# Reordering the shared expert's products at the end of a macaron block: all gate and up products first, then all down products in two PSUM banks

## Chip, cores and metric

One Trainium2 chip, one core of it. The metric is the device time of one execution in microseconds (us), lower is better. The kernel before took 842.03 us, the median of 3 runs (841.02 to 842.08).

## What is computed

The input is x, 8 batches of 256 tokens with 256 features. Three residual layers follow each other: half a mixture-of-experts layer, attention, and half a second mixture-of-experts layer with the same weights. The change touches only the end of the second mixture layer, cut to this:

```python
x = x + 0.5 * ffn(layernorm(x))
# ffn(flat):
#   each token goes to K=4 of E=64 experts (HID=64), weighted; expert e: (silu(xWg[e]) * (xWu[e])) Wd[e]
#   out  = sum of the 4 weighted expert rows of a token
#   hs   = silu(flat @ Sg) * (flat @ Su)        # shared expert, width 512
#   out += hs @ Sd
```

## The kernel before

All of x stays in SBUF as W["x"], 128 partitions by 8 batches by 2 row tiles by 256 features, and the result is added into it in place. The last phase is `last_ffn_phase`. The shared expert (class `Shared`) works in rounds, one per batch b. A round takes the columns of the normalised batch (transposed by TensorE, split by ScalarE into a high part in `act_hi` and by VectorE into a low part in `dve_lo`) and does, in two halves of two 128-wide chunks each:

- `pe_gate_up`: 24 matmuls of 128x256 into two PSUM banks of `ps_gu`;
- `act_tanh` on ScalarE (L467), then `dve_hidden` on VectorE (L474 and L478), which writes the hidden values to SBUF;
- `pe_down` (L487): products of the hidden values with `shared_down` into the bank `ps_y`, counted in the trace as 8 matmul instructions a half;
- after both halves, `dve_add` (L494) on VectorE: x of that batch plus a quarter of `ps_y`.

Batches 0 to 3 (EARLY = 4) are done ahead of the experts, batches 4 to 7 behind them. Before the change, the TensorE order behind the experts is for each batch b: gate and up of half 0; transposes of batch b + 1; down of batch b - 1, half 1 (not for batch 4); gate and up of half 1; down of half 0. One down of half 1 stands at the very end. `ps_y` and the hidden buffer exist once, so `pe_down` of half 0 waits until `dve_add` of the batch before has read `ps_y` (`x_added`), and `dve_hidden` waits for the down product that last read the same half of the hidden buffer (`down_psum`).

The routed rows come back in another way. GpSimd scatters the experts' results to the tensor `routed` in HBM. When that has landed, SyncE issues eight transfers of 1 MB (L1610), one per batch, that bring the four expert rows of every token into the SBUF space of the expert weights (`gathered`), each with a semaphore of its own (`gather_dma[b]`). The VectorE function `routed(b)` waits for its transfer, then does three additions (L1702: four rows to two; L1704: two to one; L1706: into x) with a drain behind each. SyncE waits for each of them in order (`combined`) and writes that batch to the output (L1615).

The VectorE order behind the experts is written out by hand: for each batch b `dve_hidden` half 0, `dve_add` of b - 1 (not for batch 4), `dve_lo` of b + 1, `dve_hidden` half 1, and then the `routed` calls that the table AFTER names; at the end `dve_add(7)`, `routed(6)`, `routed(7)`. Each engine runs its queue strictly in the order written. ScalarE's order is per batch: tanh of half 0, high part of the columns of b + 1, tanh of half 1, normalisation of batch b + 2.

```python
AFTER = {4: (), 5: (0, 1), 6: (2, 3), 7: (4, 5)}
for b in range(EARLY, NB):
    round_(b, b % 2, close=lambda: [routed(r) for r in AFTER[b]])
shared.dve_add(dve, LAST)
for b in range(SUMMED, NB):   # SUMMED = 6
    routed(b)
```

## Time and profile before

The profiled execution took 842.29 us. Its first to last instruction (the span) is 840.5 us; the other 1.79 us lie around it. All times in traces are counted from the start of the span.

| | value |
|---|---|
| median of 3 runs | 842.03 us |
| profiled execution / its span | 842.29 us / 840.5 us |
| TensorE (PE) busy | 778.3 us, 93% |
| VectorE (DVE) busy | 600.8 us, 71% |
| ScalarE (ACT) busy | 520.7 us, 62% |
| GpSimd (POOL) busy | 345.5 us, 41% |
| first gate and up product of batch 4 | 788.62 us |
| last operation on VectorE (L1706, batch 7) starts | 837.34 us |

The busy shares are means over the whole kernel. For a change in one stage the stretch of that stage has to be read by itself, here from 788.62 us to the end.

### The profile page before, as it was taken

The numbers are of one execution on the slowest core, as the hardware profiler recorded it, in microseconds if no ns is written. First come the engines' busy times: TensorE is split into PE (matmuls) and PEld (weight loads), VectorE is DVE, ScalarE is ACT, GpSimd is POOL, SyncE is SP. The second block draws the span as 40 slices with busy tenths as digits, with TensorE's granted clock in tenths as the row PEclk, the third lists the DMA queues.
The fourth block names the chain that finished last, engine by engine and source line by source line (L and its number), as shares of the span: only waits on it lengthen the run. The fifth ranks groups of instructions, "written<-read, shape, count | busy, mean of one in ns | idle before, by whom it ended". The sixth has DMA issues, their size and how long they took to land. (4 is left out here: it accounts for less than half of the span.)

```text
span 840.5 us, 19615 instructions
## 1 busy us (share of the span) xinstructions
PE 778.3 (93%) x6713; PEld 733.5 (87%) x6713; DVE 600.8 (71%) x1589; ACT 520.7 (62%) x1410; POOL 345.5 (41%) x479
## 2 busy tenths in 40 slices
PE   2997899977999999999999999999999979999894
PEld 1896788967999999999999999999999979988793
DVE  5675443566877888888888888888887865545477
ACT  3552354326877977877877877877877763245420
POOL 3777761327630364364364454454104004336500
PEclk9999999999999999999999999999999999999998
DMA  8670698535920011001000100100000009945392
GB/s 287 224 275 3 196 345 278 185 94 171 361 88 1 21 32 54 26 27 48 27 25 32 32 21 22 37 16 17 2 1 11 1 1 317 310 134 164 114 389 77
DMA packets 86195, 93.85 MB, mean 112 GB/s; under 512 B 6824, under 2 KB 78634, under 8 KB 85906
## 3 DMA queue, kind: packets, MB, share of 16 engines
q1 hardware_dynamic: 76688, 72.30, 26.3%
q0 software_dynamic: 9216, 20.17, 7.4%
q8 instruction: 55, 0.90, 0.4%
q14 instruction: 42, 0.34, 0.1%
q10 hardware_dynamic: 194, 0.14, 0.1%
HBM read 63.84 MB, written 38.34 MB: 122 GB/s over the span
## 5 line engine op out<-in xcount | busy, mean ns | idle before, releaser
L2087 ACT ACTIVATE attn_prob<-attn_ps_s,attn_neg_max 128x256 f32<-128x256 f32 x256 | 119.1, 473 | 24.6 <-DVE attn_neg_max L2188 24.3
L425 POOL DMA_INDIRECT slot_x<-all_route_xn,all_scatter_at x64 | 63.3, 989 | 113.5 <-DVE all_route_xn L416 95.8
L2108 ACT ACTIVATE attn_ot_hi<-attn_ps_o,all_bias 128x256 fp32r<-128x256 f32 x128 | 60.8, 475 | 63.7 <-PE attn_ps_o L62 63.0
L2193 DVE TENSOR_TENSOR attn_prob_t_lo<-attn_ps_pt,attn_prob_t_hi 128x512 fp32r<-128x512 f32 x128 | 87.3, 682 | 0.6 <-ACT attn_prob_t_hi L2095 0.5
L2188 DVE TENSOR_REDUCE attn_neg_max<-attn_ps_s 128x2 f32<-128x512 f32 x128 | 86.7, 678 | 0.0
L2214 DVE SCALAR_TENSOR_TENSOR attn_ot_lo<-attn_ps_o,all_bias,attn_ot_hi 128x256 fp32r<-128x256 f32 x128 | 61.3, 479 | 27.4 <-ACT attn_ot_hi L2108 26.0
L1984 PE MATMUL attn_ps_pt<-all_ident,attn_prob 128*128 128x128 f32 x512 | 77.3, 274 | 3.4 <-DVE attn_prob L2209 2.7
L2010 PE MATMUL attn_ps_y<-all_wo_hi,attn_ot_lo 128*128 128x256 f32 x256 | 75.6, 296 | 3.1 <-DVE attn_ot_lo L2214 3.0
L2095 ACT ACTIVATE attn_prob_t_hi<-attn_ps_pt 128x512 fp32r<-128x512 f32 x128 | 76.9, 601 | 0.4 <-PE attn_ps_pt L1984 0.4
L60 PE MATMUL attn_ps_s<-attn_keys_hi,attn_qt_lo 128*128 128x256 f32 x256 | 72.4, 283 | 0.0
L61 PE MATMUL attn_ps_o<-attn_prob_t_lo,attn_vals_hi 128*128 128x256 f32 x256 | 72.4, 283 | 0.0
L60 PE MATMUL attn_ps_o<-attn_prob_t_hi,attn_vals_lo 128*128 128x256 f32 x256 | 72.4, 283 | 0.0
L62 PE MATMUL attn_ps_o<-attn_prob_t_hi,attn_vals_hi 128*128 128x256 f32 x256 | 72.4, 283 | 0.0
L2010 PE MATMUL attn_ps_y<-all_wo_hi,attn_ot_hi 128*128 128x256 f32 x256 | 72.3, 282 | 0.0
L2010 PE MATMUL attn_ps_y<-all_wo_lo,attn_ot_hi 128*128 128x256 f32 x256 | 72.2, 282 | 0.0
L62 PE MATMUL attn_ps_s<-attn_keys_hi,attn_qt_hi 128*128 128x256 f32 x256 | 72.1, 282 | 0.0
L61 PE MATMUL attn_ps_s<-attn_keys_lo,attn_qt_hi 128*128 128x256 f32 x256 | 71.9, 281 | 0.0
L2101 ACT ACTIVATE attn_prob<-attn_prob,attn_row_rec 128x256 f32<-128x256 f32 x128 | 67.1, 524 | 7.2 <-DVE attn_row_rec L2207 6.6
L1728 POOL DMA_INDIRECT attn_gathered<-slot_y,all_slot_at x56 | 57.2, 1021 | 24.6 <-issue 24.6
L2080 ACT ACTIVATE attn_qt_hi<-attn_ps_q,all_bias 128x256 fp32r<-128x256 f32 x128 | 62.5, 488 | 1.7 <-PE attn_ps_q L62 1.6
L1984 PEld LDWEIGHTS attn_ps_pt<-all_ident,attn_prob 128*128 128x128 f32 x512 | 57.5, 140 | 5.5 <-DVE attn_prob L2209 5.3
L2199 DVE SCALAR_TENSOR_TENSOR attn_qt_lo<-attn_ps_q,all_bias,attn_qt_hi 128x256 fp32r<-128x256 f32 x128 | 60.5, 473 | 1.6 <-ACT attn_qt_hi L2080 1.6
(376 smaller groups left out, 2605.2 us busy)
## 6 DMA issues: line engine op xcount, KB each, us to landing
routed<-all_zeros SPq DMA_DIRECT2D x4, 2048.0 KB, 18.6
experts_weights<-routed SPq DMA_DIRECT2D x8, 1024.0 KB, 13.1
slot_x<-all_zeros SPq DMA_DIRECT2D x2, 2144.0 KB, 14.9
experts_slot_in<-slot_x SPq DMA_DIRECT2D x16, 268.0 KB, 2.8
ffn_weights<-in_L_ffn_Wg SPq DMA_DIRECT2D x16, 256.0 KB, 3.9
ffn_weights<-in_L_ffn_Wu SPq DMA_DIRECT2D x16, 256.0 KB, 4.3
ffn_weights<-in_L_ffn_Wd SPq DMA_DIRECT2D x16, 256.0 KB, 5.7
slot_y<-ffn_slot_out SPq DMA_DIRECT2D x16, 256.0 KB, 5.1
```

The costliest lines, as they stand in the source:

```text
L60: pe.matmul(out, left[1], right[0], start=start, stop=False)
L61: pe.matmul(out, left[0], right[1], start=False, stop=False)
L62: return pe.matmul(out, left[0], right[0], start=False, stop=stop)
L425: pool.indirect_dma_start(self.W["slot_x"], bass.IndirectOffsetOnAxis(ap=self.scatter_at[n][:, jk:jk + 1], axis=0), self.columns.xn[n][:, ...
L1984: mm = pe.transpose(ps_pt[c % 2][:, t, j * P:(j + 1) * P], prob[c % 2][:, j, t * P:(t + 1) * P], W["ident"][:, :])
L2010: mm = pe.matmul(ps_y[:, j, :], l, r, start=(h == 0 and j == 0 and n == 0), stop=(h == H - 1 and n == 2), skip_group_check=True)
L2080: act.activation(qt[c % 2][0][:, :], ps_q[:, 0:S], ACT.Identity, bias=bias(0, c % H)).then_inc(q_hi, 1)
L2087: op = act.activation(prob[c % 2][:, j, :], ps_s[c % 2][:, j, :], ACT.Exp, bias=neg_max[c % 2][:, j:j + 1], accum_out=row_sum[c % 2][:, j: ...
L2095: act.activation(prob_t[c % 2][0][:, :, :], ps_pt[c % 2][:, :, :], ACT.Copy).then_inc(pt_hi, 1)
L2101: act.activation(prob[c % 2][:, 1, :], prob[c % 2][:, 1, :], ACT.Copy, scale=row_rec[c % 2][:, 1:2]).then_inc(p1_ready, 1)
L2188: dve.tensor_reduce(neg_max[c % 2][:, :], ps_s[c % 2][:, :, :], AX.X, ALU.max, negate=True).then_inc(max_ready, 1)
L2193: dve.tensor_tensor(prob_t[c % 2][1][:, :, :], ps_pt[c % 2][:, :, :], prob_t[c % 2][0][:, :, :].bitcast(F32), ALU.subtract).then_inc(pt_re ...
```

## The change

Behind the experts TensorE now does, for batches 4 to 7, gate and up of half 0, transposes of the next batch, gate and up of half 1, and only then all down products: batch 4, 5, 6, 7, both halves each. The hidden values of batches 4 to 7 get a buffer each, in the part of the weights' space that `gathered` leaves free, so `dve_hidden` of these batches no longer waits for a down product. The down products alternate between `ps_y` (batches 4 and 6) and the bank that the router used earlier, `ps_route` (batches 5 and 7), so batch 6 waits for the addition of batch 4, and batch 7 for that of batch 5. On VectorE the additions of the shared part move behind all hidden values. The order there is, with H for `dve_hidden` (batch, half), L for `dve_lo`, R for `routed`, A for `dve_add`: H(4,0) L5 H(4,1) H(5,0) L6 H(5,1) R0 H(6,0) L7 H(6,1) R1 H(7,0) R2 H(7,1) R3 A4 R4 A5 R5 A6 R6 A7 R7. ScalarE, GpSimd and SyncE keep their queues as they are.

```diff
-        self.hidden = m.sb("shared_hidden", [P, HC, S])
+        self.ps_y = [ps_y if b < early or b % 2 == 0 else ps_y2 for b in range(NB)]
+        self.hidden = [m.sb("shared_hidden", [P, HC, S])[:, :, :]] * early
...
-        dve.wait_ge(self.down_psum, at(2 * b + half - 1))
-        dve.tensor_tensor(self.hidden[:, q, :], self.tanh[half][:, :, :], self.ps_gu[:, q, 1, :], ALU.mult).then_inc(self.hidden_ready, 1)
+        if b < self.early:
+            dve.wait_ge(self.down_psum, at(2 * b + half - 1))
+        dve.tensor_tensor(self.hidden[b][:, q, :], self.tanh[half][:, :, :], self.ps_gu[:, q, 1, :], ALU.mult).then_inc(self.hidden_ready, 1)
...
-            pe.wait_ge(self.x_added, at(b))
+            pe.wait_ge(self.x_added, at(b if b <= self.early else b - 1))
...
+        shared.hidden += [experts.weights[:, :, :].rearrange("p n w -> p (n w)")[
+            :, NB * size + n * HC * S:NB * size + (n + 1) * HC * S].rearrange("p (q s) -> p q s", s=S) for n in range(NB - EARLY)]
...
                 for b in range(EARLY, NB):
-                    round_(b, b % 2)
-                shared.pe_down(pe, LAST, 1)
+                    shared.pe_gate_up(pe, b, b % 2, 0)
+                    if exists(b + 1):
+                        columns.pe_transposes(pe, b + 1, 1 - b % 2)
+                    shared.pe_gate_up(pe, b, b % 2, 1)
+                for b in range(EARLY, NB):
+                    shared.pe_down(pe, b, 0)
+                    shared.pe_down(pe, b, 1)
...
                 for b in range(EARLY, NB):
-                    round_(b, b % 2, close=lambda: [routed(r) for r in AFTER[b]])
-                shared.dve_add(dve, LAST)
-                for b in range(SUMMED, NB):
+                    shared.dve_hidden(dve, b, 0)
+                    if exists(b + 1):
+                        columns.dve_lo(dve, b + 1, 1 - b % 2)
+                    if b == LAST:
+                        routed(2)
+                    shared.dve_hidden(dve, b, 1)
+                    if EARLY < b < LAST:
+                        routed(b - EARLY - 1)
+                routed(3)
+                for b in range(EARLY, NB):
+                    shared.dve_add(dve, b)
                     routed(b)
```

## Rows read from the trace of the kernel before

**Rows 1.** The page: busy time of the engines over the whole span.
```profile
PE 778.3 (93%) x6713; PEld 733.5 (87%) x6713; DVE 600.8 (71%) x1589; ACT 520.7 (62%) x1410; POOL 345.5 (41%) x479
```

**Rows 2.** Busy time in stretches of 2 us, with granted clock and DMA.
```profile
core 0: us, PE busy (x) PEld busy (x) DVE busy (x) ACT busy (x) POOL busy (x), PEclk, DMA share, GB/s
...
814.00:816.00 2.00, 1.71 (x10) 1.40 (x9) 1.93 (x4) 0.60 (x1) 0.00 (x0) 1.00 1.07 383
...
834.00:836.00 2.00, 0.00 (x0) 0.00 (x0) 1.83 (x3) 0.00 (x0) 0.00 (x0) 0.50 0.00 0
```

**Rows 3.** Timeline of VectorE: start, duration, then line and tiles, idle before.
```profile
793.78 0.68 DVE L254 TENSOR_TENSOR ffn_xt1lo<-ffn_ps_xt,ffn_xt1hi 128x512 fp32r<-128x512 f32 x1
795.74 0.69 DVE L474 SCALAR_TENSOR_TENSOR ffn_shared_tanh<-ffn_shared_tanh,ffn_ps_gate_up 128x512 f32<-128x512 f32 x1 [1.28 <-ACT ffn_shared_tanh L467]
...
805.42 0.69 DVE L474 SCALAR_TENSOR_TENSOR ffn_shared_tanh<-ffn_shared_tanh,ffn_ps_gate_up 128x512 f32<-128x512 f32 x1 [2.21 <-ACT ffn_shared_tanh L467]
...
806.78 1.22 DVE L1702 TENSOR_TENSOR ffn_sums<-experts_weights 128x1024 f32<-128x1024 f32 x1
...
814.45 0.68 DVE L254 TENSOR_TENSOR ffn_xt1lo<-ffn_ps_xt,ffn_xt1hi 128x512 fp32r<-128x512 f32 x1
815.05 0.69 DVE L474 SCALAR_TENSOR_TENSOR ffn_shared_tanh<-ffn_shared_tanh,ffn_ps_gate_up 128x512 f32<-128x512 f32 x1
...
824.77 0.69 DVE L474 SCALAR_TENSOR_TENSOR ffn_shared_tanh<-ffn_shared_tanh,ffn_ps_gate_up 128x512 f32<-128x512 f32 x1 [0.62 <-ACT ffn_shared_tanh L467]
...
831.83 0.69 DVE L494 SCALAR_TENSOR_TENSOR all_x<-ffn_ps_y,all_x 128x512 f32<-128x512 f32 x1
832.44 1.22 DVE L1702 TENSOR_TENSOR ffn_sums<-experts_weights 128x1024 f32<-128x1024 f32 x1
...
835.28 1.22 DVE L1702 TENSOR_TENSOR ffn_sums<-experts_weights 128x1024 f32<-128x1024 f32 x1
...
837.34 0.69 DVE L1706 TENSOR_TENSOR all_x<-all_x,ffn_total 128x512 f32<-128x512 f32 x1
```

**Rows 4.** Timeline of TensorE: batch 4, the halves of batch 5, the last downs.
```profile
791.58 0.64 PE L245 MATMUL ffn_ps_xt<-all_ident,ffn_xn 128*128 128x128 f32 x4
791.98 0.36 PE L60 MATMUL ffn_ps_gate_up<-all_xt_hi,all_gate_lo 128*128 128x256 f32 x1
...
794.91 1.89 PE L487 MATMUL ffn_ps_y<-all_shared_down,ffn_shared_hidden 128*128 128x256 f32 x8
796.45 0.47 PE L60 MATMUL ffn_ps_gate_up<-ffn_xt1hi,all_gate_lo 128*128 128x256 f32 x1
...
804.59 1.89 PE L487 MATMUL ffn_ps_y<-all_shared_down,ffn_shared_hidden 128*128 128x256 f32 x8
...
824.30 3.97 PE L487 MATMUL ffn_ps_y<-all_shared_down,ffn_shared_hidden 128*128 128x256 f32 x16 [0.20 <-DVE all_x L494]
```

**Rows 5.** Timeline of ScalarE in batch 4, the same columns.
```profile
792.28 0.59 ACT L250 ACTIVATE ffn_xt1hi<-ffn_ps_xt 128x512 fp32r<-128x512 f32 x1
795.11 0.60 ACT L467 ACTIVATE ffn_shared_tanh<-ffn_ps_gate_up 128x512 f32<-128x512 f32 x1 [2.24 <-PE ffn_ps_gate_up L62]
795.61 1.08 ACT L236 ACTIVATE ffn_xn<-all_x,all_norm 128x256 f32<-128x256 f32 x2
```

**Rows 6.** SyncE's transfers: timeline, then landing times of the first and second.
```profile
795.01 0.36 SPq L1610 DMA_DIRECT2D experts_weights<-routed  x1
...
795.42 0.46 SPq L1610 DMA_DIRECT2D experts_weights<-routed  x1
...
experts_weights<-routed SPq DMA_DIRECT2D x1, 1024.0 KB, 4.9
...
experts_weights<-routed SPq DMA_DIRECT2D x1, 1024.0 KB, 8.4
```

**Rows 7.** Line L1610 by itself: first and last issue, time to landing.
```profile
L1610 SPq DMA_DIRECT2D experts_weights<-routed x8: 359/476/1098, 795.0 to 799.4; - x8
...
DMA to landing us min/median/max: 4.9/13.1/20.6
```

More of the change, by code:

```diff
@@ L431, with __init__ @@
 class Shared:
-    def __init__(self, m, W, columns, ps_gu, ps_y):
-        self.W, self.columns, self.ps_gu, self.ps_y = W, columns, ps_gu, ps_y
+    def __init__(self, m, W, columns, ps_gu, ps_y, ps_y2, early):
+        self.W, self.columns, self.ps_gu, self.early = W, columns, ps_gu, early
+        self.ps_y = [ps_y if b < early or b % 2 == 0 else ps_y2 for b in range(NB)]
         self.tanh = [m.sb(f"shared_tanh{n}", [P, 2, S]) for n in range(2)]
-        self.hidden = m.sb("shared_hidden", [P, HC, S])
+        self.hidden = [m.sb("shared_hidden", [P, HC, S])[:, :, :]] * early
         self.gu_psum, self.down_psum, self.tanh_ready, self.hidden_ready, self.x_added = m.sems(
@@ L482, in pe_down @@
         if half == 0:
-            pe.wait_ge(self.x_added, at(b))
+            pe.wait_ge(self.x_added, at(b if b <= self.early else b - 1))
         for j in range(J):
             for q in (2 * half, 2 * half + 1):
-                mm = pe.matmul(self.ps_y[:, j, :], self.hidden[:, q, j * P:(j + 1) * P], self.W["shared_down"][:, q, :],
+                mm = pe.matmul(self.ps_y[b][:, j, :], self.hidden[b][:, q, j * P:(j + 1) * P],
+                               self.W["shared_down"][:, q, :],
                                start=(q == 0 and j == 0), stop=(q == HC - 1), skip_group_check=True)
@@ L493, in dve_add @@
         dve.wait_ge(self.down_psum, at(2 * b + 2))
-        dve.scalar_tensor_tensor(out=self.W["x"][:, b, :, :], in0=self.ps_y[:, :, :], scalar=0.25,
+        dve.scalar_tensor_tensor(out=self.W["x"][:, b, :, :], in0=self.ps_y[b], scalar=0.25,
                                  in1=self.W["x"][:, b, :, :], op0=ALU.mult, op1=ALU.add).then_inc(self.x_added, 1)
@@ L1559, in last_ffn_phase @@
     EARLY = 4
-    AFTER = {4: (), 5: (0, 1), 6: (2, 3), 7: (4, 5)}
-    SUMMED = 6
     LAST = NB - 1
@@ L1569, in last_ffn_phase @@
         ps_gu = m.ps("gate_up", [P, HC, 2, S])
-        ps_y = m.ps("y", [P, J, D])
+        ps_y = m.ps("y", [P, J, D])[:, :, :]
         logits_bank, rank_bank = (ps_route[:, S + n * J * E:S + (n + 1) * J * E].rearrange("p (j e) -> p j e", e=E) for n in range(2))
@@ L1577, in last_ffn_phase @@
         router = Router(m_route, W, columns1, 1, 2, ps_route[:, 0:S], logits_bank, rank_bank)
-        shared = Shared(m, W, columns, ps_gu, ps_y)
+        shared = Shared(m, W, columns, ps_gu, ps_y, ps_route[:, :].rearrange("p (j d) -> p j d", j=J), EARLY)
         gu_banks = [ps_gu[:, q, :, :].rearrange("p s t -> p (s t)") for q in range(HC)]
@@ L1635, in round_ @@
                         columns.pe_transposes(pe, b + 1, 1 - u)
-                    if b not in (0, EARLY):
+                    if b > 0:
                         shared.pe_down(pe, b - 1, 1)
@@ L1690, in round_ @@
                     between()
-                    if b not in (0, EARLY):
+                    if b > 0:
                         shared.dve_add(dve, b - 1)
```

## Prediction

> **What bounds the kernel now.** The page first: TensorE is busy for 93% of the span and VectorE for 71% [rows 1], which would make TensorE the bound. That mean doesn't hold for the stage that the change touches. So I read the busy time in stretches of 2 us from the first product behind the experts (788.62 us) to the end. Up to about 806 us TensorE is full and VectorE has holes. From 806.78 us on VectorE is full: 1.93 of 2.00 us at 814 us, where TensorE has 1.71, and 1.83 of 2.00 us at 834 us, where TensorE has nothing left [rows 2]. Then the timeline of VectorE. Its first `routed` starts at 806.78 us and its last operation at 837.34 us, and the only idle time between is 0.62 us before the first step of H(7,1) (`dve_hidden` of batch 7, half 1) [rows 3]. So the end of the kernel is a queue of VectorE work without a gap that begins at 806.78 us. Everything that decides about its end is its start and what is in it. Two sides can move it: less work behind the start, or an earlier start.
>
> What sets the start? R0 (`routed(0)`) stands directly behind H(5,1), which starts at 805.42 us, after 2.21 us of waiting for the tanh, that is for TensorE's second half of batch 5 [rows 3]. It doesn't wait for data: the first transfer is issued at 795.01 us and lands 4.9 us later, at 799.9 us [rows 6].
>
> **TensorE's new times.** A half of gate and up takes 2.93 us (791.98 to 794.91 us, no down product in front of it), transposes take 0.40 us (791.58 to 791.98 us), a down half takes 1.54 us from its start to the next product's (794.91 to 796.45 us) and at most 1.99 us where two follow each other (3.97 / 2) [rows 4]. Two down halves stand before H(5,1)'s tanh now, that of (4,0) and that of (4,1); both move away. Batch 5 then starts at 794.91 us, its first half ends at 797.84 us, transposes at 798.24 us, and the second half at 801.17 us; before, it ended at 804.59 us, where the next down product starts [rows 4].
>
> Does anything else hold that half? The first product of batch 5 needs the low part of its columns, which ends at 793.78 + 0.68 = 794.46 us [rows 3], 0.45 us before 794.91 us: no stall. The transposes of batch 6 need rows that ScalarE finishes at 795.61 + 1.08 = 796.69 us [rows 5], before 797.84 us. The low part of batch 6 follows its first half by the same steps (tanh 0.20 us behind the half, H 0.63 us behind the tanh's start, low part 1.36 us behind H), so 797.84 + 0.20 + 0.63 + 1.36 + 0.68 = 800.71 us, again 0.46 us before 801.17 us.
>
> **VectorE's new start.** From the end of a half to the start of the tanh it is 0.20 us (794.91 to 795.11 us) [rows 4, 5], from there to H 0.63 us (795.11 to 795.74 us) [rows 3, 5]. H(5,1) so starts at 801.17 + 0.83 = 802.00 us. H takes 1.36 us (805.42 to 806.78 us) [rows 3], so R0 starts at 803.36 us instead of 806.78 us: 3.42 us earlier.
>
> **What is in the queue behind it.** Before: eight R, four H (both halves of batches 6 and 7), one low part, three A (`dve_add` of batches 5 to 7; that of batch 4 lies ahead of 806.78 us), 0.62 us idle. After: eight R, four H, one low part, four A. One R is 2.84 us (832.44 to 835.28 us), one A 0.61 us (831.83 to 832.44 us), the low part 0.60 us (814.45 to 815.05 us) [rows 3]. A4 is new in the queue: + 0.61 us. The idle 0.62 us goes if H(7,1) no longer comes too early for its tanh.
>
> Walking through it: R0 803.36 to 806.20 us; H(6,0) to 807.56; L7 to 808.16; H(6,1); R1 from 809.6 to 812.46; H(7,0) to 813.82; R2 to 816.66; H(7,1) to 818.02; R3 to 820.86; A4 and R4 to 824.31; A5 and R5 to 827.76; A6 and R6 to 831.21; A7, R7. Each of these has something to wait for:
>
> - R0 and R1 for transfers that land at 799.9 and 795.42 + 8.4 = 803.8 us [rows 6]; they want them at 803.4 and 809.6 us. The eighth is issued at 799.4 us and lands at most 20.6 us later, at 820.0 us [rows 7]; R7 wants it near 832 us. Hidden.
> - TensorE now waits for VectorE once. R0 stands ahead of H(6,0) and L7, so batch 7's first product, free at 807.43 us (801.17 + 2.93 + 0.40 + 2.93), waits for the low part's end at 807.56 + 0.68 = 808.24 us. TensorE loses 0.8 us and ends the gate and up products at 808.3 + 2 x 2.93 = 814.2 us. Queued behind this wait are all down products; who waits for those is below.
> - H(6,1) wants its tanh, which is through at 807.43 + 0.20 + 0.63 = 808.26 us; VectorE is there at 808.16 us: + 0.10 us. H(7,0) could start at 812.1 us, VectorE comes at 812.46 us; H(7,1) at 815.0, VectorE comes at 816.66 us. No wait, so the 0.62 us are gained.
> - The down products: 8 x 1.54 to 8 x 1.99 us [rows 4] is 12.3 to 15.9 us from 814.2 us, so 826.5 to 830.1 us. A4 wants the first two by 820.86 us (they end by 818.2 us), A5 the next by 824.31 us (by 822.2 us), A6 by 827.76 us (by 826.1 us), A7 by 831.21 us (by 830.1 us). The new waits of the second bank pair (batch 6 for A4, which ends at about 821.5 us, batch 7 for A5 at about 824.9 us) hold TensorE for nothing at 1.99 us a half (it comes to batch 6 at 822.2 us), and for 1.1 us at 1.54 us a half; 824.9 + 2 x 1.99 = 828.9 us is still ahead of 831.21 us. Since the second half of batch 7 has 1.1 us to spare at the slow end of the range, I put the downs at nothing. If that cover were gone, each us more is one us of the end.
>
> The removed wait of `dve_hidden` on `down_psum` costs nothing before (VectorE's idle rows there name the tanh [rows 3]) and nothing after. The other buffer for the hidden values and the other bank change no shape; I see no row that prices an address. The nearest is that H takes 0.69 us a step both with and without transfers running; I take 0, and 0.1 us on either side for the range. SyncE's queue: the output of batch 0 is asked for 3.4 us earlier, behind all eight transfers already issued by 799.4 us [rows 7]. The end behind the last VectorE operation is unchanged: 840.5 - 837.34 = 3.16 us with its own 0.69 us in it.
>
> **Sum.** - 3.42 + 0.61 - 0.62 + 0.10 = - 3.33 us. Against the profiled execution: 842.29 - 3.33 = 838.96 us. That execution lies 0.26 us above the median of the three, 842.03 us, so the predicted median is 842.03 - 3.33 = 838.7 us. The length of TensorE's work isn't shorter by anything; its last product would end near 829 us as before (828.27 us) [rows 4]. The gain is all in what VectorE has to do while TensorE works.
>
> **Rivals.**
>
> The first is a wait in the place of the one removed, at R0. The transfers have not been waited for so far: R0 came 6.9 us behind the landing that the trace gives. With X for the time at which R0 may really go, the kernel takes 838.7 + (X - 803.36) us if X is later than 803.36 us; H(6,0), L7 and so TensorE are queued behind it, but VectorE remains the bound. At X = 806.7 us nothing is gained: 842.0 us. For it: the second transfer lands 3.9 us behind the first though 1 MB at the 383 GB/s of the stretch at 814 us [rows 2] needs 2.7 us, so landings are not regular, and all eight are in the queue by 799.4 us. Against it: the row has 799.9 us, 3.4 us early, and the landings of the first two are in the order of issue [rows 6]. I give 0.10. The Trainium skill (DMA: Bandwidth & Descriptors, Queues, rings and completion order) says that each copy is spread over up to 16 rings and that completion is not first in, first out. By that rule the first transfer could end as late as its neighbours, and with the second one's landing (803.8 us) for both, the kernel would be at 839.1 us; the trace shows the first 3.9 us ahead of it.
>
> The second is TensorE as the bound, by its clock, and ends slower. Eight down halves in a row, cut by waits for A4 and A5, follow a stretch that is itself cut once by 0.8 us. The granted clock reads 1.00 at 814 us and 0.50 at 834 us, with nothing on TensorE in the latter [rows 2]: the lower of the two levels, 1.2 GHz, is there after TensorE has stood still. If it fell before the downs, they would take 8 x 3.08 to 8 x 3.98 us, so end at 838.8 to 846.0 us, and A7 and the steps of R7 up to its last (0.61 + 2.06 us) would put the last operation at 841.5 to 848.7 us instead of 837.34 us: 846 to 853 us, in the middle 850 us. It decides from the point at which a half takes (831.21 - 814.2) / 8 = 2.1 us on the mean. Against it: in the stretch at 814 us TensorE stands for 0.29 us of 2 and the clock stays at 1.00 [rows 2], and the expected gaps are 0.8 us before batch 7 and, at 1.54 us a half, 1.1 us before the downs of batch 6 (820.4 to 821.5 us) and 0.3 us before those of batch 7. I give 0.05. The Trainium skill (TensorE: Matmul & The Clock Gate, A second HAM failure mode: psum-queue depth-cycling) describes a kernel whose clock swings because TensorE, going round PSUM banks, idles shortly between groups; that is the shape of the new down sequence, and by it the time would be this rival's. The 1.00 beside waits of 0.2 to 0.3 us before down products speaks against it here.
>
> The third is a loss of part of the gain: one of the ties above (0.45 us twice for the low part, 0.1 us at H(6,1)) is missed, or VectorE's operations get longer under the transfers. 1 us of it gives 839.7 us; 0.10, nearly all of it still faster.
>
> **How the numbers follow.** Forecast 838.7 us with 0.75 (837.9 to 839.5 us), partial loss 0.10 (to 840.4 us), late transfer 0.10 (two thirds of it within 0.2% of 842.03 us, the rest faster), clock 0.05. A measurement of this kernel tells 0.2%, 1.7 us, from no change; faster is below 840.3 us. That makes faster 0.87, same 0.08, slower 0.05. The range 837.6 to 840.5 us holds the forecast, the spread of the runs (the three lie 1.06 us apart) and the partial loss.
>
> **What would show it.** R0 starts near 803.4 us and is not preceded by a wait on a transfer; VectorE has less than 0.3 us idle between H(5,1) and the end; TensorE shows one stall of 0.8 us before batch 7, ends gate and up at 814.2 us and its last down before 830.1 us; the additions never wait for TensorE; the last L1706 starts near 834.0 us and the span is 837.2 us. It would be wrong if VectorE shows idle time released by a transfer or a down product, if the granted clock is below 1.00 before 830 us, or if the stage starts at another time than 788.62 us.

## The result and the profile after

The changed kernel takes 837.8 us (median of 22 executions, 835.59 to 841.57) against 841.7 us before (22 executions, 839.30 to 845.65). The ratio is 0.995, 95% interval 0.9939 to 0.9961, that is 4.2 us less (3.3 to 5.1). The forecast was 3.33 us less. In the first run below, beside 29 other executions of the kernel before, the ratio was 0.9961 (0.9948 to 0.9974), that is 3.3 us less (2.2 to 4.4). The rows of the stage itself, which don't carry the spread of the rest of the kernel, give 3.54 us.

The profiled execution took 840.84 us, 3.0 us above the median of its kernel; only part of that lies in the changed stage. The page of the changed kernel:

```profile
span 839.1 us, 19615 instructions
...
PE 781.0 (93%) x6713; PEld 736.0 (88%) x6713; DVE 601.2 (72%) x1589; ACT 520.2 (62%) x1410; POOL 345.4 (41%) x479
```

The busy times are those of [rows 1] but for PE and PEld (the weight loads), which have 2.7 and 2.5 us more. Part of this shows in the stretches of 2 us (columns as in [rows 2]):

```profile
786.00:788.00 2.00, 1.13 (x4) 0.68 (x4) 1.55 (x9) 0.19 (x1) 1.53 (x2) 1.00 0.25 89
788.00:790.00 2.00, 0.56 (x2) 0.57 (x3) 0.37 (x1) 1.38 (x4) 0.92 (x2) 0.74 0.21 70
790.00:792.00 2.00, 2.00 (x12) 2.00 (x11) 0.00 (x0) 0.00 (x0) 1.44 (x2) 0.50 0.18 66
...
814.00:816.00 2.00, 2.00 (x19) 2.00 (x18) 1.83 (x4) 0.16 (x1) 0.00 (x0) 1.00 1.02 420
```

The granted clock is 0.50, the lower of the two levels (1.2 GHz), at 790 us, while TensorE does the first half of batch 4. At 814 us TensorE has no hole any more; before it was busy for 1.71 us of 2 there [rows 2]. The timeline of TensorE in the changed kernel:

```profile
789.43 0.58 PE L60 MATMUL ffn_ps_gate_up<-all_xt_hi,all_gate_lo 128*128 128x256 f32 x1 [1.78 <-ACT experts_slot_out L714]
...
793.68 0.64 PE L245 MATMUL ffn_ps_xt<-all_ident,ffn_xn 128*128 128x128 f32 x4
...
810.38 0.39 PE L60 MATMUL ffn_ps_gate_up<-ffn_xt1hi,all_gate_lo 128*128 128x256 f32 x1 [0.79 <-DVE ffn_xt1lo L254]
...
816.24 3.62 PE L489 MATMUL ffn_ps_y<-all_shared_down,experts_weights 128*128 128x256 f32 x16
819.70 3.62 PE L489 MATMUL ffn_ps_route<-all_shared_down,experts_weights 128*128 128x256 f32 x16
823.72 3.69 PE L489 MATMUL ffn_ps_y<-all_shared_down,experts_weights 128*128 128x256 f32 x16 [0.41 <-DVE all_x L497]
827.25 3.62 PE L489 MATMUL ffn_ps_route<-all_shared_down,experts_weights 128*128 128x256 f32 x16
```

The first half of batch 4 takes 793.68 - 789.43 = 4.25 us at the low clock instead of the 2.96 us (788.62 to 791.58 us) of the trace before: 1.29 us of this execution are not the change's. The stall before batch 7 is 0.79 us (forecast 0.8). Both halves of a batch's down products take 3.46 us from start to start (816.24 to 819.70), the only wait before them is 0.41 us, and the last ends at 830.87 us. The timeline of VectorE:

```profile
804.07 0.69 DVE L475 SCALAR_TENSOR_TENSOR ffn_shared_tanh<-ffn_shared_tanh,ffn_ps_gate_up 128x512 f32<-128x512 f32 x1 [1.31 <-ACT ffn_shared_tanh L468]
...
805.44 1.22 DVE L1710 TENSOR_TENSOR ffn_sums<-experts_weights 128x1024 f32<-128x1024 f32 x1
...
810.25 0.69 DVE L475 SCALAR_TENSOR_TENSOR ffn_shared_tanh<-ffn_shared_tanh,ffn_ps_gate_up 128x512 f32<-128x512 f32 x1
...
818.67 0.69 DVE L475 SCALAR_TENSOR_TENSOR ffn_shared_tanh<-ffn_shared_tanh,ffn_ps_gate_up 128x512 f32<-128x512 f32 x1
...
833.23 0.69 DVE L497 SCALAR_TENSOR_TENSOR all_x<-ffn_ps_route,all_x 128x512 f32<-128x512 f32 x1
...
835.89 0.69 DVE L1714 TENSOR_TENSOR all_x<-all_x,ffn_total 128x512 f32<-128x512 f32 x1
```

No row behind 804.07 us has a bracket: H(6,1) at 810.25 and H(7,1) at 818.67 us find their tanh ready, and A7 at 833.23 us finds its down products done 2.4 us earlier. From R0 to the last operation it is 30.45 us; before it was 837.34 - 806.78 = 30.56 us [rows 3].

**A measure for the stage.** Start times in the stage differ by up to 6.5 us between profiles, before anything changed has run (first shared product behind the experts at 785.28 to 791.75 us in kernels with the same code up to there). So I call "tail" the time from the start of the experts' last down product on TensorE (785.71 us before, 786.53 us in the changed kernel's profile) to the start of VectorE's last operation. What lies ahead of the tail is the same work in every kernel here but p5, which adds one operation there (it fills the matrix of p5's last products). The tail reads 51.63 us before and 49.36 us after, of which 1.29 us are the low clock: 48.07 us.

| kernel | tail, us | against the changed one | median, us (n) | ratio to before (95%) |
|---|---|---|---|---|
| before | 51.63 | + 3.54 | 841.7 (22) | 1 |
| changed | 48.07 + 1.29 | 0 | 837.8 (22) | 0.995 (0.9939 to 0.9961) |
| t0_after, the same | 48.09 | 0.0 | 838.01 (12) | 0.9961 (0.9948 to 0.9974) |
| e1_down4_back | 51.53 | + 3.4 | 842.30 (12) | 1.0007 (0.999 to 1.0025) |
| e2_r0_behind_l7 | 49.56 | + 1.5 | 839.64 (12) | 0.9977 (0.9961 to 0.9993) |
| b1_one_bank | 53.14 + 1.52 | + 5.1 | 843.55 (12) | 1.0017 (1.0002 to 1.0032) |
| x1_before_r0_ahead | 51.09 | + 3.0 | 841.28 (10) | 0.9984 (0.9971 to 0.9997) |
| x2_before_r_spread | 48.64 | + 0.6 | 839.09 (11) | 0.9967 (0.995 to 0.9984) |
| x3_spread_no_wait | 46.60 | - 1.5 | 835.34 (6) | 0.993 (0.9905 to 0.9956) |
| e4_no_wait_first_half, twice | 46.04, 46.03 | - 2.0 | 835.89 (6), 835.67 (8) | 0.9936 (0.9915 to 0.9957), 0.9936 (0.9913 to 0.996) |
| p3_gpsimd_three | 48.06 | 0.0 | 838.62 (5) | 0.9952 (0.9933 to 0.9971) |
| p4_gpsimd_four_sums_first | 48.52 | + 0.4 | 837.74 (5) | 0.9945 (0.9926 to 0.9963) |
| p5_last_sum_on_tensore | 44.60 | - 3.5 | 833.88 (6) | 0.9908 (0.9886 to 0.9931) |

The second number in a tail is what the low clock adds to the first half of batch 4. The intervals are 2 to 4 us wide, so differences of 1 us rest on the tails. The two kernels that have two profiles each repeat theirs within 0.02 us; the others have one profile.

### The profile page after: what moved, and what is told of

The parts are those of the page before. It is cut to its first block and busy times, and to the rows that moved or that the text cites. A ratio compares the mean times of both kernels' runs of the same rounds, so it can differ in the third digit from the quotient of the medians.

```text
span 839.1 us, 19615 instructions
## 1 busy us (share of the span) xinstructions
PE 781.0 (93%) x6713; PEld 736.0 (88%) x6713; DVE 601.2 (72%) x1589; ACT 520.2 (62%) x1410; POOL 345.4 (41%) x479
```

## The experiments

**t0_after: the changed kernel again.**

> The changed kernel once more, beside the kernel before on the same chip, to see how the difference of a step repeats and whether the granted clock between the last expert product and the first shared product is an accident of one execution. Theory (VectorE's queue sets the end, TensorE's clock in the first half of batch 4 shifts both kernels alike): the profile shows R0 14.7 us behind the first product of batch 4 when the clock there reads 1.00 (16.0 us with 1.3 us of it at the low level, as in the first profile), no idle time on VectorE from there on, and a time 3.3 to 3.9 us below the kernel before. Rival (the change itself brings the low clock in front of batch 4): the profile shows 0.50 there again, and the gain depends on it.

Its timelines of TensorE, then of VectorE:

```profile
786.31 0.39 PE L60 MATMUL ffn_ps_gate_up<-all_xt_hi,all_gate_lo 128*128 128x256 f32 x1 [1.78 <-ACT experts_slot_out L714]
...
789.27 0.65 PE L245 MATMUL ffn_ps_xt<-all_ident,ffn_xn 128*128 128x128 f32 x4
```

```profile
801.03 1.22 DVE L1710 TENSOR_TENSOR ffn_sums<-experts_weights 128x1024 f32<-128x1024 f32 x1
...
831.49 0.69 DVE L1714 TENSOR_TENSOR all_x<-all_x,ffn_total 128x512 f32<-128x512 f32 x1
```

The first half takes 2.96 us again, R0 starts 801.03 - 786.31 = 14.72 us behind the first product (theory 14.7; before 18.16), and the queue of VectorE is 30.46 us long. The wait ahead of the first half is the same 1.78 us as in the profile with the low clock, so the fall doesn't come with the change each time: the same gap ended at either level. The fall shows in two of the nine profiles that have this gap, the first one of the changed kernel and that of b1. Both are kernels with the changed order; that the change has no part in how often it comes is likely, since the code up to there is the same, but not shown.

**e1_down4_back: the two down halves of batch 4 in their old places.**

```diff
                     if exists(b + 1):
                         columns.pe_transposes(pe, b + 1, 1 - b % 2)
+                    if b == EARLY + 1:
+                        shared.pe_down(pe, EARLY, 1)
                     shared.pe_gate_up(pe, b, b % 2, 1)
-                for b in range(EARLY, NB):
+                    if b == EARLY:
+                        shared.pe_down(pe, EARLY, 0)
+                for b in range(EARLY + 1, NB):
```

> One part undone: on TensorE the two down halves of batch 4 go back to their old places, one ahead of batch 5, one between its halves; VectorE's order, the separate hidden buffers and the two banks stay as in the changed kernel. Theory (the gain is that H(5,1) and with it the queue of VectorE starts earlier): R0 starts 3.2 to 3.4 us later behind the first product of batch 4 (18.0 instead of 14.7 us), VectorE stays full from there, and the kernel is 3.1 to 3.4 us slower than the changed one, within 0.5 us of the kernel before. Rival (the gain comes from the second bank, the separate buffers or the later additions): the time stays within 1 us of the changed kernel.

Its timeline of VectorE; the first product of batch 4 starts at 791.75 us in it:

```profile
808.53 0.69 DVE L475 SCALAR_TENSOR_TENSOR ffn_shared_tanh<-ffn_shared_tanh,ffn_ps_gate_up 128x512 f32<-128x512 f32 x1 [3.03 <-ACT ffn_shared_tanh L468]
809.90 1.22 DVE L1714 TENSOR_TENSOR ffn_sums<-experts_weights 128x1024 f32<-128x1024 f32 x1
...
840.36 0.69 DVE L1718 TENSOR_TENSOR all_x<-all_x,ffn_total 128x512 f32<-128x512 f32 x1
```

Its TensorE, the down products of batch 6:

```profile
828.18 5.34 PE L489 MATMUL ffn_ps_y<-all_shared_down,experts_weights 128*128 128x256 f32 x16 [3.87 <-DVE all_x L497]
```

R0 is 18.15 us behind the first product instead of 14.72, the queue behind it is 30.46 us as in the changed kernel, and the tail is 3.4 us longer. Two moved down halves are nearly the whole gain; with them back, the second bank, the buffers and the later additions leave 0.1 us by the tail and nothing by the ratio (1.0007). TensorE waits for 3.87 us ahead of batch 6 here, and its products then take 5.34 us instead of 3.62, in spite of the two banks. It costs nothing, since VectorE isn't idle anywhere behind R0: once more VectorE is the bound.

**e2_r0_behind_l7: R0 behind H(6,0) and the low part.**

```diff
                     if exists(b + 1):
                         columns.dve_lo(dve, b + 1, 1 - b % 2)
+                    if b == LAST - 1:
+                        routed(0)
                     if b == LAST:
                         routed(2)
                     shared.dve_hidden(dve, b, 1)
-                    if EARLY < b < LAST:
-                        routed(b - EARLY - 1)
+                    if b == LAST - 1:
+                        routed(1)
```

> One change of order on VectorE: R0 goes behind H(6,0) and the low part of batch 7, so that TensorE doesn't wait for it. Theory (VectorE bounds): VectorE is idle for 1.5 us ahead of H(6,0), whose tanh comes 1.5 us behind the end of H(5,1); TensorE's stall of 0.8 us ahead of batch 7 goes; the kernel is 1.4 to 1.6 us slower than the changed one. Rival (TensorE bounds, and the stall is what keeps the gain small): 0.5 to 0.8 us faster.

One row of its VectorE, two of its TensorE:

```profile
801.48 0.69 DVE L475 SCALAR_TENSOR_TENSOR ffn_shared_tanh<-ffn_shared_tanh,ffn_ps_gate_up 128x512 f32<-128x512 f32 x1 [1.41 <-ACT ffn_shared_tanh L468]
```

```profile
807.79 0.39 PE L60 MATMUL ffn_ps_gate_up<-ffn_xt1hi,all_gate_lo 128*128 128x256 f32 x1 [0.79 <-DVE experts_weights L480]
...
819.76 3.69 PE L489 MATMUL ffn_ps_y<-all_shared_down,experts_weights 128*128 128x256 f32 x16 [1.93 <-DVE all_x L497]
```

H(6,0) comes behind 1.41 us of idle time, and the tail is 1.49 us longer. The stall of TensorE, which I thought would go, only moved by half a batch: it now waits for H(6,1), with 0.79 us. It has no price of its own, in either place: the rival, TensorE as the bound, falls.

**x1_before_r0_ahead: the kernel before, R0 ahead of H(5,1).** The same hook, `ahead`, serves x2.

```diff
                     if exists(b + 1):
                         columns.dve_lo(dve, b + 1, 1 - u)
+                    ahead()
                     shared.dve_hidden(dve, b, 1)
...
-    AFTER = {4: (), 5: (0, 1), 6: (2, 3), 7: (4, 5)}
+    AHEAD = {4: (), 5: (0,), 6: (), 7: ()}
+    AFTER = {4: (), 5: (1,), 6: (2, 3), 7: (4, 5)}
```

> The kernel before with one call moved: R0 goes ahead of H(5,1), into the 2.2 us in which VectorE waits for that tanh. TensorE's order is the old one. If only the time at which VectorE's first R starts counted (the forecast's wording), 2.2 us would be gained. Theory now (a lead of VectorE is worth only what no later tanh takes back: with the old order of products H(6,1) can't start before 815.05 us in the trace of before, where it came without a gap): VectorE is idle for some 2.3 us ahead of H(6,1), and 0 to 0.5 us are gained.

Its VectorE:

```profile
803.24 1.21 DVE L1704 TENSOR_TENSOR ffn_sums<-experts_weights 128x1024 f32<-128x1024 f32 x1
...
815.17 0.69 DVE L474 SCALAR_TENSOR_TENSOR ffn_shared_tanh<-ffn_shared_tanh,ffn_ps_gate_up 128x512 f32<-128x512 f32 x1 [2.19 <-ACT ffn_shared_tanh L467]
...
823.59 0.68 DVE L494 SCALAR_TENSOR_TENSOR all_x<-ffn_ps_y,all_x 128x512 f32<-128x512 f32 x1
824.36 0.69 DVE L474 SCALAR_TENSOR_TENSOR ffn_shared_tanh<-ffn_shared_tanh,ffn_ps_gate_up 128x512 f32<-128x512 f32 x1
...
836.93 0.69 DVE L1708 TENSOR_TENSOR all_x<-all_x,ffn_total 128x512 f32<-128x512 f32 x1
```

R0 starts 3.7 us earlier, counted from the first product (803.24 - 788.75 = 14.49 instead of 18.16 us), as early as in the changed kernel. Here H(5,1), 1.36 us, still stands behind it, so the real lead is 2.3 us. All of it is gone at H(6,1), which has 2.19 us of idle time ahead of it and starts 26.42 us behind the first product, as before (815.05 - 788.62 = 26.43 us [rows 3]). The tail is still 0.54 us shorter, by a smaller hole ahead of H(7,1): 0.77 us from A6 to it (823.59 to 824.36 us), where it was 1.30 us before. An early R0 is worth what no later tanh takes back. The changed order of products takes the later tanhs along.

**x2_before_r_spread: the kernel before, R0, R2 and R4 each ahead of a second H.**

```diff
-    AFTER = {4: (), 5: (0, 1), 6: (2, 3), 7: (4, 5)}
+    AHEAD = {4: (), 5: (0,), 6: (2,), 7: (4,)}
+    AFTER = {4: (), 5: (1,), 6: (3,), 7: (5,)}
```

> The kernel before with its old order of products, one bank and one hidden buffer; only VectorE's order is changed: one R ahead of each second H (R0 ahead of H(5,1), R2 ahead of H(6,1), R4 ahead of H(7,1)) and one behind it. Theory (a full queue of VectorE from the landing of the first transfer on is the gain, and the order of the products only a way to it): no idle of more than 0.5 us on VectorE behind R0, the last operation 2.8 to 3.1 us earlier than before, so 0.6 to 0.3% off the time, about 0.5 us short of the changed kernel. Rival (the gain needs the down products behind all gate and up products and the second bank): within 1 us of the kernel before, with the idle time on VectorE moved to H(6,1) and H(7,1).

```profile
798.89 1.21 DVE L1704 TENSOR_TENSOR ffn_sums<-experts_weights 128x1024 f32<-128x1024 f32 x1
...
830.12 0.69 DVE L1708 TENSOR_TENSOR all_x<-all_x,ffn_total 128x512 f32<-128x512 f32 x1
```

No wait stands between these two rows of VectorE, 31.23 us apart. The tail is 2.99 us shorter than before, 0.57 us longer than the changed kernel's. With the old product order, one bank and one buffer, 85% of the gain is there by the tail (2.99 of 3.54 us): it comes from a full queue of VectorE, and the order of the products is one way to fill it. By the medians 2.75 us are gained, which agrees but tells less (ratio 0.995 to 0.9984).

**b1_one_bank: the changed kernel with ps_y alone.**

```diff
-        self.ps_y = [ps_y if b < early or b % 2 == 0 else ps_y2 for b in range(NB)]
+        self.ps_y = [ps_y] * NB
...
-            pe.wait_ge(self.x_added, at(b if b <= self.early else b - 1))
+            pe.wait_ge(self.x_added, at(b))
```

> The changed kernel with one part undone: all down products use the one bank ps_y, so those of batch b wait for the addition of batch b - 1. Theory (the second bank is what lets the down products of a batch run beside VectorE's R): each of A5, A6 and A7 now follows a chain of A, 3.62 us of down products and the next A, against the 3.45 us of A and R, so VectorE is idle for some 0.2 to 0.9 us ahead of each of the three; the last operation starts 0.6 to 2.7 us later, at the low end if only the difference of the two lengths counts, and TensorE is idle for up to 7 us in all in between. Rival (the second bank does nothing, VectorE alone bounds): the same as the changed kernel, 42.2 us from the transposes of batch 5 to the last operation on VectorE.

Its TensorE, the down products of batches 4 to 7; its stretch of 4 us around those of batch 5; and two rows of VectorE:

```profile
816.18 3.62 PE L489 MATMUL ffn_ps_y<-all_shared_down,experts_weights 128*128 128x256 f32 x16
823.67 5.38 PE L489 MATMUL ffn_ps_y<-all_shared_down,experts_weights 128*128 128x256 f32 x16 [3.88 <-DVE all_x L497]
829.93 3.69 PE L489 MATMUL ffn_ps_y<-all_shared_down,experts_weights 128*128 128x256 f32 x16 [0.88 <-DVE all_x L497]
834.50 3.69 PE L489 MATMUL ffn_ps_y<-all_shared_down,experts_weights 128*128 128x256 f32 x16 [0.88 <-DVE all_x L497]
```

```profile
824.00:828.00 4.00, 4.00 (x12) 3.23 (x11) 2.05 (x3) 0.00 (x0) 0.00 (x0) 0.57 0.29 102
```

```profile
829.09 0.69 DVE L497 SCALAR_TENSOR_TENSOR all_x<-ffn_ps_y,all_x 128x512 f32<-128x512 f32 x1 [2.90 <-PE ffn_ps_y L489]
...
833.66 0.69 DVE L497 SCALAR_TENSOR_TENSOR all_x<-ffn_ps_y,all_x 128x512 f32<-128x512 f32 x1 [1.21 <-PE ffn_ps_y L489]
```

The expectation (0.6 to 2.7 us) missed: the tail is 5.1 us longer. Ahead of batch 5 TensorE stands for 3.88 us until A4 is done, the granted clock reads 0.57 behind that, and these down products take 5.38 us instead of 3.62. VectorE waits 2.90 us for them and 1.21 us each for the next two, 5.3 us in all. So the second bank is worth 5 us in this order of products, and it is a necessary part of it. Two things were missing in the expectation. A round of A, down products and next A takes 4.57 us (829.09 to 833.66 us), so each of the three waits would be some 1.2 us even at the full clock, not 0.2 to 0.9 us. And A4 stands behind R3, 3.9 us after TensorE is ready for batch 5; behind this wait the clock is low, which adds 1.76 us (5.38 - 3.62) to the first of the three.

**e4_no_wait_first_half, e4b_no_wait_again: TensorE's wait for the evictions behind the first half of batch 4.**

```diff
-                pe.wait_ge(experts.out_ready, experts.at(experts.QUADS))
                 for b in range(EARLY, NB):
                     shared.pe_gate_up(pe, b, b % 2, 0)
                     if exists(b + 1):
                         columns.pe_transposes(pe, b + 1, 1 - b % 2)
+                    if b == EARLY:
+                        pe.wait_ge(experts.out_ready, experts.at(experts.QUADS))
                     shared.pe_gate_up(pe, b, b % 2, 1)
```

> TensorE's wait for the last two evictions of the experts (slot_out) moves from ahead of the first half of batch 4 to ahead of its second half; the first half writes banks 0 and 1, which these evictions don't read. Theory (the start of VectorE's queue sets the end, one to one): the first shared product starts 1.8 us earlier (some 1.7 us of idle time on TensorE go), R0 starts 1.7 us earlier and still behind the landing of its transfer, and the kernel is 1.6 to 1.9 us faster than the changed one, up to 3 us where the low clock in that first half goes with the gap. Rival (a transfer becomes the bound): R0 waits for its transfer, and less than 0.8 us is gained.

> The same kernel as e4_no_wait_first_half, beside the next two on one chip, since it had only 6 executions: 1.6 to 1.9 us below the changed kernel, so 5.1 to 5.5 us below the kernel before (3.54 by the rows of the end, and the 1.7 us of the gap).

The tail is 2.03 us shorter than the changed kernel's, both times, a little more than the 1.6 to 1.9 us expected, and the ratio to before is 0.9936 twice. The first shared product follows the last expert product's start by 0.78 us (781.92 to 782.70 us) instead of 2.91 us, and the half itself takes 0.09 us longer. An earlier start of the queue counts in full, since all tanhs come along. The next bound is near. Issue and time to landing of the first transfer in e4:

```profile
791.22 0.36 SPq L1613 DMA_DIRECT2D experts_weights<-routed  x1
...
experts_weights<-routed SPq DMA_DIRECT2D x1, 1024.0 KB, 6.2
```

It lands at 797.4 us; R0 starts at 797.50 us there, straight behind H(5,1).

**x3_spread_no_wait: x2 with the same move of the wait.** Its edit is the sum of x2's and e4's, in the old round.

> x2_before_r_spread (old order of products, one bank, R spread on VectorE) with TensorE's wait for the expert evictions moved behind the first half of batch 4 as in e4. Theory (both edits act on the same queue, one on its filling, one on its start): 1.6 to 1.9 us faster than x2, 0.4 to 1 us slower than e4, 4.3 to 5 us below the kernel before; R0 now comes within 0.3 us of the landing of its transfer. Rival (the transfer bounds now): VectorE is idle ahead of R0 for over 0.5 us, and less than 1.3 us is gained over x2.

The tail is 2.04 us shorter than x2's and 0.57 us longer than e4's. R0 starts at 798.31 us, 1.2 us behind the landing of its transfer (issued at 792.25 us, 4.9 us to landing), not within 0.3 us of it as expected, and waits for nothing. The medians of x3 and e4b (835.34 and 835.67 us) don't tell the two apart. Both edits act on the same queue and add up.

**p3_gpsimd_three: R0 to R2 on GpSimd.**

```diff
+    OFF = 3
...
+                for b in range(OFF):
+                    pool.wait_ge(gather_dma[b], DMA)
...
+                    for j in range(J):
+                        pool.tensor_tensor(rows[:, j, 0:2, :], rows[:, j, 0:2, :], rows[:, j, 2:4, :], ALU.add)
+                    pool.drain()
+                    pool.tensor_tensor(rows[:, :, 0, :], rows[:, :, 0, :], rows[:, :, 1, :], ALU.add)
+                    pool.drain()
+                    pool.tensor_tensor(W["x"][:, b, :, :], W["x"][:, b, :, :], rows[:, :, 0, :], ALU.add).then_inc(off_done, 1)
```

> The changed kernel with R0, R1 and R2 on GpSimd, which is idle behind its last scatter; VectorE keeps R3 to R7. 8.5 us of VectorE's queue go. Theory (VectorE's queue was the bound, TensorE is next): TensorE's stall ahead of batch 7 goes, the down products end 0.8 us earlier and VectorE has idle time ahead of some of A4 to A7; the kernel is 2.0 to 2.6 us faster than the changed one, not 8.5. Rival (GpSimd and VectorE disturb each other where both read two operands from SBUF): GpSimd's three R take 18 us alone by its rows of the attention part (0.74 us for 128x256, 8 of them an R); if VectorE's L1702 forms take 1.5 times as long beside them, the gain is below 1 us.

VectorE's R3, and what GpSimd does beside it:

```profile
814.58 1.76 DVE L1726 TENSOR_TENSOR ffn_sums<-experts_weights 128x1024 f32<-128x1024 f32 x1
816.41 1.60 DVE L1728 TENSOR_TENSOR ffn_total<-ffn_sums 128x512 f32<-128x512 f32 x1
...
819.78 0.69 DVE L497 SCALAR_TENSOR_TENSOR all_x<-ffn_ps_y,all_x 128x512 f32<-128x512 f32 x1
```

```profile
813.99 3.48 POOL L1639 TENSOR_TENSOR experts_weights<-experts_weights 128x512 f32<-128x512 f32 x2
817.61 1.53 POOL L1641 TENSOR_TENSOR experts_weights<-experts_weights 128x512 f32<-128x512 f32 x1
```

The tail is that of the changed kernel (48.06 us): 8.5 us of work are off VectorE and nothing is gained. Two causes show, and they add up. VectorE now stands idle ahead of each H of batches 6 and 7, where R0 to R2 used to lie, so of the 8.5 us only 2.7 are left at R3: it starts 26.65 us behind the first product (814.58 - 787.93) instead of 29.32 us (in t0_after). That is the theory's 2.0 to 2.6 us. Then R3 takes 5.20 us (814.58 to 819.78 us) instead of 2.85, and A4 with R4 3.74 us instead of 3.44, beside GpSimd: 2.65 us are lost again. The rival had it right, a gain below 1 us by the two engines' disturbing each other.

**p4_gpsimd_four_sums_first: R0 to R3 on GpSimd, VectorE's sums ahead of the additions, and e4's move.** On VectorE, behind all H:

```diff
+                summed(4)
+                summed(5)
+                finish(4)
+                summed(6)
+                finish(5)
+                summed(7)
+                finish(6)
+                finish(7)
```

`summed` is the first two additions of `routed` in place, `finish` is A and the third.

> A candidate that takes up what the runs so far showed: R0 to R3 on GpSimd, TensorE's wait for the expert evictions moved behind the first half of batch 4, and on VectorE the sums of the routed rows of batches 4 to 7 made in place ahead of their A, so that behind the last down product only A7 and one addition are left. Theory (TensorE is the bound then): gate and up end 2.6 us earlier than in the changed kernel by the rows, the last operation follows the last down product's end by about 1.5 us, and the kernel is 5 to 7 us faster than the changed one. Rival (the engines disturb each other, or GpSimd's fourth batch ends last): 2 to 4 us.

```profile
814.53 2.13 DVE L1746 TENSOR_TENSOR experts_weights<-experts_weights 128x1024 f32<-128x1024 f32 x1
816.73 1.59 DVE L1748 TENSOR_TENSOR experts_weights<-experts_weights 128x512 f32<-128x512 f32 x1
```

```profile
819.24 5.38 PE L489 MATMUL ffn_ps_y<-all_shared_down,experts_weights 128*128 128x256 f32 x16 [3.70 <-DVE all_x L497]
```

The tail is 48.52 us, 2.5 us longer than e4's. With four batches on GpSimd the two-operand additions of VectorE are slow for longer: four of 128x1024 take 2.11 to 2.28 us instead of 1.22, four of 128x512 1.6 us instead of 0.69, two more 0.81 us, 7.8 us in all. VectorE has no idle time from its first sum (810.66 us) to the end, so it is still the bound, and these 7.8 us lie in its queue. TensorE waits 3.70 us for the late A4 and is again slow behind that wait (5.38 us for what takes 3.62), but nobody waits for it. Not 5 to 7 us faster than the changed kernel, but 0.4 us slower by the tail: both the theory and the rival's 2 to 4 us missed.

**p5_last_sum_on_tensore: a piece of R7 on TensorE.**

```diff
+                pe.wait_ge(halved, 1)
+                last = gathered[LAST][:, :, :].rearrange("p (j k) d -> p j k d", k=K)
+                for j in range(J):
+                    for k in range(2):
+                        mm = pe.matmul(shared.ps_y[LAST][:, j, :], ident4[:, :], last[:, j, k, :],
+                                       start=False, stop=True, skip_group_check=True)
...
-                for b in range(EARLY, NB):
+                for b in range(EARLY, LAST):
                     shared.dve_add(dve, b)
                     routed(b)
+                    if b == LAST - 2:
+                        last = gathered[LAST][:, :, :].rearrange("p (j k) d -> p j k d", k=K)
+                        dve.wait_ge(gather_dma[LAST], DMA)
+                        dve.tensor_tensor(last[:, :, 0:2, :], last[:, :, 0:2, :], last[:, :, 2:4, :], ALU.add).then_inc(halved, 1)
```

> e4_no_wait_first_half with the second half of batch 7's routed sum on TensorE: VectorE halves the rows in place ahead of R6's turn, four products with four times the unit matrix add the two remaining rows into the bank of batch 7 behind its down products, and A7 is the last operation. Theory (VectorE's queue bounds, TensorE has 2 us to spare at the end): VectorE's queue is shorter by two steps of 0.77 us, TensorE's longer by 1.8 us, which is still hidden; 1.3 to 1.5 us faster than e4. Rival (TensorE is the bound as soon as anything is added to it): no gain, A7 waits for TensorE.

TensorE's added products, and the last operation on VectorE:

```profile
824.12 1.99 PE L1667 MATMUL ffn_ps_route<-experts_weights,ffn_ident 128*128 128x256 f32 x8 [0.20 <-DVE experts_weights L1752]
```

```profile
827.50 0.69 DVE L1755 SCALAR_TENSOR_TENSOR all_x<-ffn_ps_route,all_x 128x512 f32<-128x512 f32 x1 [0.17 <-issue]
```

TensorE is done at 826.1 us, 1.4 us ahead of A7. The tail is 1.43 us shorter than e4's and the ratio to before is 0.9908 (0.9886 to 0.9931), 833.88 us: the fastest version here, 3.5 us below the changed kernel by the tail. In it R0 starts at 798.50 us and its transfer, issued at 792.20 us with 6.3 us to landing, lands at 798.5 us: the start of the queue is now at the data.

## Why the prediction was right, and where it was wrong

**The bound.** Right: VectorE's queue. e1, e2 and e4 move its start by + 3.43, fill it with a hole of 1.41, and move it by - 2.0 us, and the tail follows by + 3.4, + 1.5 and - 2.0 us; p5 shortens it and gains that.

**The start of the queue.** Right to 0.02 us: R0 14.72 us behind the first product, forecast 803.36 - 788.62 = 14.74. The ties held: the low parts of batches 5 and 6 stall nobody, and TensorE loses 0.79 us before batch 7. The start gives 3.44 us of the 3.54.

**The last two terms of the sum were mis-sized.** "- 0.62 + 0.10" for the idle time ahead of H(7,1) and the tie at H(6,1). The queue went from 30.56 to 30.46 us, so the three terms behind the start (+ 0.61 - 0.62 + 0.10 = + 0.09) measured - 0.10. H(6,1) follows the low part by 0.61 us, without any wait. And the hole ahead of H(7,1) was larger than its row's 0.62 us by the hand-over to the next operation: from A6 to H(7,1) it is 824.77 - 823.47 = 1.30 us from start to start in the trace before, where an A without a wait behind it takes 0.61 us [rows 3], so the hole was worth 0.69 us. The sum is 3.54 us by the rows, not 3.33. A6 in the trace of the kernel before:

```profile
823.47 0.68 DVE L494 SCALAR_TENSOR_TENSOR all_x<-ffn_ps_y,all_x 128x512 f32<-128x512 f32 x1
```

**The range was placed too high and too narrow.** The step is "the spread of the runs (the three lie 1.06 us apart)". 22 executions of the same kernel lie 6.35 us apart, and of the changed one 5.98 us. The range's low end, 837.6 us, lay 1.1 us under the forecast. The changed kernel's own median, 837.8 us, is just inside it, but the measured ratio on the median of the kernel before, 841.7 us, puts the kernel at 837.5 us, 0.1 us outside. The forecast and its range hung on 842.03 us, the median of three executions, which lies 0.33 us above that of 22; counted from 841.7 us the same range is 837.3 to 840.2 us and holds 837.5 us. Of the 0.9 us between the forecast's 3.33 and that ratio's 4.2 us, 0.2 us are the terms above; the rest isn't in the rows of the stage. It lies inside the ratio's interval (3.3 to 5.1 us), and the 3.3 us of t0_after lie on the other side of the rows' 3.54. That it is chance is my reading, not shown. Where the spread comes from shows in part: the first product with the output weights of attention starts at 206.3 us before and at 202.1 to 208.2 us in the profiles of the other kernels, all with the same code up to there, while from it to the last one it is 485.3 us before, 485.2 us in t0_after and 485.9 us in e1. The first layer, ahead of attention, varies.

**"Everything that decides about its end is its start and what is in it"** was too short. x1 has R0 as early as the changed kernel and gains 0.54 us, since H(6,1) took back the 2.3 us of lead. The walk through the queue had looked at each tanh and so got the number; the sentence alone would have promised 2.2 us for x1.

**The rivals.** The late transfer didn't happen: in the changed kernel the first one, issued at 795.82 us with 4.9 us to landing, was there at 800.7 us, 4.7 us ahead of R0 (3.4 us in t0_after, where the first half has no low clock). It is what comes next (e4, p5). The clock rival named a mechanism that is real in this kernel, but it didn't happen in the changed one: TensorE's only wait among the down products was 0.41 us, and the clock stayed at 1.00 to its last product. With one bank (b1) it stood for 3.88 us, the clock read 0.57 behind that, and the kernel was slower than before, by 0.17%. By the Trainium skill (TensorE: Matmul & The Clock Gate, A second HAM failure mode: psum-queue depth-cycling) short idle times between groups of products, going round PSUM banks, can let the clock swing. The changed kernel doesn't show it: its waits between such groups were short and the clock stayed up. Among the down products the low level came behind waits of 3.70 to 3.88 us, with one bank (b1) as with two (e1, p4). And one sentence of "what would show it wrong" did come true: the clock was at 0.50 before 830 us, in the first half of batch 4, ahead of all that the change does. The stage also started at another time than 788.62 us (789.43 us), ahead of the change too. The low clock cost 1.29 us in that execution; of the other profiles only b1's has it (1.52 us).

**The down products.** "In the range of 1.54 to 1.99 us a half" the truth is 1.73 us; the wait before batch 6 is 0.41 us, that before batch 7 none, and A7 had 2.4 us to spare, where I had put 1.1 us at the slow end.

## What to carry to other kernels

When an in-order engine ends the kernel, walk through its queue with the earliest time of every input: a lead lasts until the next operation whose input isn't earlier too (x1), and filling the holes ahead of these operations brings most of what a reordering of the engine that feeds it brings (x2 against the changed kernel). Where the reader of a PSUM bank and the products that fill it take turns at the end of the queue, the second bank is what keeps them apart (b1, 5 us); a long wait of TensorE, with the slow products behind it, costs nothing as long as the last engine doesn't wait for them (e1, p4). Don't take the median of three executions for that of the kernel in the forecast, nor their spread for the kernel's in the range.

## What the runs showed of the hardware that I had not expected

- **GpSimd and VectorE slow each other down where both read two operands from SBUF.** VectorE's 128x512 addition took up to 1.60 us beside GpSimd instead of 0.69, its 128x1024 addition 1.50 to 2.28 us instead of 1.22; the additions with one operand in PSUM kept their 0.69 us (p3, p4). GpSimd's own 128x512 addition went from 1.29 to 1.53 us and more (up to 2.07 us in p4). The Trainium skill (SBUF — State Buffer, Who interferes with whom) says that a VectorE instruction with two SBUF inputs contends with a GpSimd instruction that reads SBUF, and one with a single SBUF input does not; the rows agree with both halves.
- **The same idle gap on TensorE ended at either clock.** 1.78 us ahead of batch 4, with a part-busy stretch before it, left the clock at 1.00 in seven of nine profiles and at 0.50 in two (the changed kernel's first, and b1's), which cost 1.29 and 1.52 us.
- **Among the down products the low clock came only behind the long waits, with one bank as with two.** Waits of 0.41 us (changed kernel), 1.17 us (p3) and 1.93 us (e2) were followed by 3.69 us for 16 products, at a granted clock of 1.00; waits of 3.70 us (p4), 3.87 us (e1) and 3.88 us (b1) by 5.34 to 5.38 us, with the clock at 0.50 to 0.58 in the stretches behind them.
- **The first transfer's time to landing isn't fixed.** It took 4.9 us before and in the changed kernel and 4.8 to 5.1 us in seven others, but 5.9 us in p4 and 6.2 to 6.3 us in e4, e4b and p5. These four have TensorE's wait moved; x3 has that too and took 4.9 us, so the cause stays open. The issue itself doesn't come earlier with the move: it follows the start of the experts' last down product by 9.3 us before (785.71 to 795.01 us), in the changed kernel and in e4 (781.92 to 791.22 us).
